# The second product of the scores over 128 rows in place of 96

**Profile.** One profiled execution on the slowest core, in us unless ns is written; L12 is line 12 of the kernel. 1 busy time (PEld: TensorE's weight loads), 2 busy tenths in 40 slices (PEclk: granted clock), 3 DMA queues, 4 the chain that ended last, 5 costly groups with the idle time before them and its releaser, 6 DMA issues.

```text
span 801.8 us, 27816 instructions
## 1 busy us (share of the span) xinstructions
PE 775.5 (97%) x11373; PEld 508.6 (63%) x11373; DVE 600.3 (75%) x1556; ACT 468.8 (58%) x811; POOL 619.9 (77%) x632
## 2 busy tenths in 40 slices
PE   6899999999999999999999999999999999889996
PEld 2255666566656665666566656665666678767774
DVE  4878787878787868687868786878687733686887
ACT  4346666665666666656665666666656683234553
POOL 6778899889989898899799889988999993113443
PEclk9789999999999999999999999999999999989999
DMA  4620404040404040404041304120423300000000
GB/s 145 134 62 2 95 2 104 2 94 2 104 2 94 2 104 3 93 13 93 2 95 27 79 2 94 41 65 8 88 52 76 102 3 2 2 2 2 15 14 27
DMA packets 18796, 39.00 MB, mean 49 GB/s; under 512 B 2720, under 2 KB 10304, under 8 KB 18560
## 3 DMA queue, kind: packets, MB, share of 16 engines
q1 hardware_dynamic: 16624, 35.68, 20.1%
q10 hardware_dynamic: 2064, 1.70, 0.7%
HBM read 5.53 MB, written 1.05 MB: 8 GB/s over the span
## 4 chain that ended last, share of the span: by engine, by line
PE 74%; issue 12%; POOL 8%; DVE 2%; DMA 1%; POOLq 0%; ACT 0%; DVEq 0%; ACTq 0%
PE bank L591 14%; PE bank L588 14%; PE bank L542 10%; PE bank L605 10%; PE bank L609 8%; PE bank L619 8%; POOL prob_lo L1330 4%; POOL prob_lo L1310 4%; PE bank L490 2%; PE bank L491 2%; PE bank L492 2%; PE bank L590 2%; PE bank L553 2%; DVE part_max L1006 1%; DMA ops<-max_rows 1%
## 5 line engine op out<-in xcount | busy, mean ns | idle before, releaser
L1310 POOL TENSOR_TENSOR prob_lo<-prob 128x512 f16<-128x512 f32 (+1 forms) x576 | 556.2, 993 | 72.0 <-ACT prob L839 69.5
L839 ACT ACTIVATE prob<-bank 128x512 f32<-128x512 f32 (+1 forms) x576 | 328.8, 573 | 227.9 <-PE bank L591 216.8
L1006 DVE TENSOR_REDUCE part_max<-bank 128x1 f32<-128x512 f32 x384 | 238.2, 682 | 50.7 <-PE bank L542 49.0
L588 PE MATMUL bank<-ops 128*128 128x512 f16 (+3 forms) x640 | 222.7, 348 | 0.2 <-DMA ops<-max_rows 0.2
L591 PE MATMUL bank<-ops 96*128 96x512 f16 (+3 forms) x640 | 220.9, 350 | 0.0
L605 PEld LDWEIGHTS bank<-v_ext,prob 128*128 128x128 bf16 x2176 | 128.1, 98 | 114.7 <-issue 33.9
L605 PE MATMUL bank<-v_ext,prob 128*128 128x65 f16 x2176 | 162.1, 194 | 0.7 <-ACT prob L839 0.7
L619 PE MATMUL bank<-v_ext,prob_lo 128*128 128x65 f16 x2176 | 160.2, 194 | 1.0 <-POOL prob_lo L1310 0.9
L609 PE MATMUL bank<-v_ext,prob 128*128 128x64 f16 x2176 | 160.4, 193 | 0.0
L1003 DVE CUSTOM_DVE_ANT_0 bank<-bank,wide_max 128x128 f32<-128x128 f32 (+3 forms) x256 | 117.9, 522 | 14.1 <-PE bank L542 12.5
L619 PEld LDWEIGHTS bank<-v_ext,prob_lo 128*128 128x128 f16 x2176 | 105.0, 98 | 1.4 <-POOL prob_lo L1310 1.3
(11 more groups left out here) (165 smaller groups left out, 1179.8 us busy)
## 6 DMA issues: line engine op xcount, KB each, us to landing
ops<-pair_qk SPq DMA_DIRECT2D x62, 256.0 KB, 4.3
ops<-pair_qk SPq DMA_DIRECT2D x15, 512.0 KB, 4.6
w2T<-pair_qk SPq DMA_DIRECT2D x8, 256.0 KB, 5.7
w1T<-pair_qk SPq DMA_DIRECT2D x7, 256.0 KB, 5.8
w_cur<-w_all ACTq DMA_DIRECT2D x7, 192.0 KB, 4.7
x_sb<-in_L_attn_x_dram SPq DMA_DIRECT2D x4, 256.0 KB, 4.4
oT<-in_L_attn_w_kv_up_dram SPq DMA_DIRECT2D x1, 1024.0 KB, 8.4
ops<-pair_qk SPq DMA_DIRECT2D x8, 128.0 KB, 2.9
```

What stands on the lines that cost most here:

```text
L588: nc.tensor.matmul(part, ops[h][:, KA, keys], ops[h][:, QA, qs], start=True, stop=False)
L839: nc.scalar.activation(prob[:, n % RING, 0:width], score_bank[n % 2][:, 0:width], ACT.Exp).then_inc(exps, 1)
L1006: ins = nc.vector.tensor_reduce(part_max[:, t, g:g + 1], src[:, 0:n], AX.X, ALU.max)
L1310: nc.gpsimd.tensor_tensor(prob_lo[:, n % RING, 0:width], src, hi_of(src), ALU.subtract).then_inc(lo_pool, 1)
```

**Old kernel.**

| what | value |
|---|---|
| median of 3 runs | 803.6 us (803.44 to 805.21) |
| the profiled execution | 803.56 us, its span 801.8 us |
| busy: TensorE matmul / weight load | 775.5 us (97%) / 508.6 us (63%) |
| busy: GpSimd / VectorE / ScalarE | 619.9 / 600.3 / 468.8 us |
| granted TensorE clock, mean of the span | 0.979 |
| granted clock, 0 to 40 / 40 to 120 us | 0.81 / 0.97 |
| granted clock, 120 to 665 / 665 to 802 us | 1.00 / 0.95 |
| TensorE in the chain that ended last | 74% of the span |
| L588 and L591 in that chain | 14% and 14% |

**Reference program.**

```python
latent_kv = x @ w_kv_down
kv = latent_kv @ w_kv_up
k, v = (kv[..., :HD], kv[..., HD:])       # HD = 16 * 64 here
q = (x @ w_q).reshape(Bx, Tx, 16, 64)
att = jnp.einsum('bqhd,bkhd->bhqk', q, k) * 64 ** (-0.5)
att = jnp.where(causal, att, -jnp.inf)
att = jax.nn.softmax(att, axis=-1)
y = jnp.einsum('bhqk,bkhd->bqhd', att, v).reshape(Bx, Tx, HD)
return y @ w_out
```

**Patch.** One constant is changed. The second product reads 128 rows of both operands; the zeros that the start writes reach from row 64 to row 127 of them, in place of row 64 to row 95. Row 64 is overwritten as before.

```diff
-KB = 96
+KB = P
 ...
 # where KB is used, unchanged
 last = nc.tensor.matmul(part, ops[h][0:KB, KBS, keys], ops[h][0:KB, QB, qs], start=False, stop=True)
 ...
 for h in range(2):
     nc.gpsimd.memset(ops[h][MROW:KB, QB, :], 0.0)
     settle(nc.gpsimd.memset(ops[h][MROW:KB, KBS, :], 0.0))
```

**Effect.** New time over old: 0.9961, so close to no change.

The kernel after the change takes 800.97 us, the median of 9 runs (799.30 to 803.01), against 803.68 us before, 9 runs (803.29 to 806.41): a ratio of 0.9961, with a 95% interval of 0.9949 to 0.9972. The profiled execution has a span of 799.0 us, where that of before has 801.8 us. So it is faster by 0.39%, and the prediction of no change missed.

The account below looks back on a forecast made before the run. The prediction took TensorE to bound the kernel where the change acts; matmuls, loads and fill summed to 0 us, at most some 1.3 us, giving 803.7 us, between 802.4 and 805.3 us.

Parts of the forecast that it names:

- TensorE bounds the scores: Between 40 and 665 us TensorE is busy nearly all the time; time gained or lost by 640 matmuls reaches the end.
- A 96-row matmul holds the pipeline for the same 0.22 us as a 128-row one: Second product of the scores, 512 columns: 0.22 us to the next start at 96 or 128 rows, so 0 us.
- The number of rows doesn't set the cost: Matmuls of the scores: the cost goes by columns, which stay, so more rows add no time; lengths are 0.38 us both.
- The weight loads differ by 2 ns and are hidden: Second product's loads: 98 ns at 128 rows, 96 ns at 96; hidden they add nothing, all exposed 1.3 us.
- The wider zero fill is hidden: At the start on GpSimd: 64 rows for 32; even four doubled fills, 7.2 us more, hide in 12.22 us idle.
- The strongest way to a slower end: Clock 0.97 from 40 to 665 us: about 16 us lost, end near 820 us; slower by over 0.2% had 0.09.

Follow-up runs that it names:

- a second time: The kernel after the change, without any edit, run once more against the kernel before: 800.42 us against 804.01 us, ratio 0.9964.

**Why the prediction was wrong.**

The change made the kernel 0.39% faster (ratio 0.9961, 0.9949 to 0.9972; a second time 0.9964, 0.9948 to 0.9980), and the main cause is this: **a matmul that follows one with another number of rows holds TensorE's pipeline a little longer, and the change takes two such changes of rows out of each of the 640 score blocks.** Between two landmarks 570 us apart (the third and the last of 32 transposes of the row maxima), at full clock and with TensorE busy nearly throughout, that is worth 1.82 us for 582 blocks, 3.1 ns each, and about 2.0 us over all 640. The rest of the difference lies outside that stretch and is taken up at the end of this section.

Point by point:

- *TensorE bounds the scores, so what one of the 640 matmuls gains or loses reaches the end nearly whole.* Right: the lead over the kernel before grows evenly, by 3.1 ns with each second product.
- *A 96-row matmul holds the pipeline for the same 0.22 us as a 128-row one, so the step costs by columns alone.* This is the step that failed: the sum had 0 us for the matmuls, and the steps out of the second product alone were 1.95 us shorter between the landmarks after the change. The two rows were compared at two decimals of a microsecond, where 640 matmuls make 6.4 us of each 10 ns. In the mean of all pairs the 512-column second product took 219.3 ns to the next 128-row matmul before and 215.3 ns after. The groups by line, which give nanoseconds, had the difference in them before the change: 382 ns for the 96-row product, 380 ns for the 128-row one.
- *The number of rows doesn't set the cost.* Taken alone it doesn't; a change of it from one matmul to the next does. With 65 rows in place of 96 the step was the same 219.3 ns and the stretch the same 569.9 us. With 96 rows in both products the second one went back to 215.0 ns where it stands behind the first (96 behind 96), and the first one, 96 behind 128, took 219.2 ns. Changes of rows put into another place, the products of the probabilities' rest with the values, cost there too: between the landmarks 1.33 us with all 2,176 of them at 96 rows, where they come in runs and the rows change once a run, and 3.12 us with every second one at 96 rows.
- The price of one excursion to fewer rows (down to 96 and back to 128), from the steps of before against after, matmul by matmul between the landmarks: 3.4 ns at the matmul with fewer rows, 3.1 ns at the first one back at 128 (435 of the 582; behind the others 64-row products follow), and 2.3 and 0.9 ns given back by the two behind that (215.0 ns at 512 columns, where 215.7 ns are usual). In sums these are 1.95, 1.36 and -1.34 us; with -0.15 us of all other steps they make up the 1.82 us. The weight load and the matmul behind it always change their rows together, so which of the two pays is not shown.
- *The weight loads differ by 2 ns and are hidden.* Right. The Trainium skill ("TensorE: Matmul & The Clock Gate", section "LDWEIGHTS (loading the stationary operand)") says that a load of 32 rows takes as long as one of 128. The trace agrees to a few nanoseconds, with medians of 93 ns at 64 rows, 96 ns at 96 and 97 or 98 ns at 128.
- *The wider zero fill is hidden.* Right: 64 rows took 1.80 us as 32 did, and the fill alone, with the product left at 96 rows, gave no gain (805.05 us against 804.02 us, and the stretch between the landmarks 569.94 us against 569.95 us). The 1 us that this kernel took longer lies ahead of that stretch and behind it, and its cause stays open.
- *The strongest way to a slower end is a lower clock with more rows.* It did not come: the granted clock was 1.00 from 60 to 640 us in every kernel.

The Trainium skill ("TensorE: Matmul & The Clock Gate", section "Why this matters for your kernels") says that a single matmul over 32 rows takes the time of one over 128. The trace agrees for matmuls that stand behind their like: 215.0 ns with 96 behind 96, 215.3 to 215.8 ns with 128 behind 128. The Trainium skill ("TensorEngine Tiling (Array Packing)", section "Key Properties") says that a change of the tiling mode drains TensorE. The trace shows a cost where the 64-row products of the maxima follow the second product: the step is 309 to 313 ns in place of 215 to 219, some 95 ns more. The change from 128 to 96 rows costs about a twenty-fifth of that.

What stays open is the other part, about 0.7 us of the 2.7 us between the medians in the first comparison and 1.6 us of 3.6 us in the second. It lies outside the long stretch. In the profiles of four kernels whose second product has fewer than 128 rows, the clock was 0.81 between 667 and 676 us, right behind the scores; in four profiles of three kernels with 128 rows there it was 1.00. Before, the stretch from 670.0 to 673.3 us was granted 0.50, the lower of the two levels (1.2 GHz of 2.4), with 31 matmuls in it where the kernel after has 63. From the last landmark to the end the four profiles with that drop took 165.1 to 166.2 us, and the four without it 163.5 to 164.6 us. How long TensorE was busy between 667 and 676 us differs little (7.2 to 7.5 us of the 9 with the drop and without it, and 8.57 us in one profile without it). Whether the rows decided that was not settled. Fewer rows somewhere are not enough, as both kernels with 96 rows in the products of the probabilities' rest kept the clock; nor does the plain time sort them: the last first product of the scores began at 666.0, 667.0, 667.3 and 668.6 us with the drop, and at 663.7, 665.1, 667.4 and 668.8 us without it. The clock is not the whole difference: runs at an equal mean clock of 0.984 to 0.985, on one chip, had spans of 800.9 us and more before, and of 799.3 us and less after.

**What to carry to other kernels.**

Where TensorE is the limit, keep the number of contraction rows the same from matmul to matmul: zeros that fill an operand up to 128 rows cost nothing that these traces show, in the matmul or in the load, and each excursion to fewer rows costs about 3 ns here, as measured with 65 and with 96 rows. If some products must have fewer rows, put them one behind the other, as the price is paid for each change and not for each matmul. For a change that acts on hundreds of instructions read nanoseconds (the mean of a group, or the distance between two landmarks in a busy stretch), as two decimals of a microsecond hide more than the whole effect.

**What was not expected of the hardware.**

A matmul that nothing was done to became slower because of the one ahead of it: when the products of the probabilities' rest were cut to 96 rows, the 128-row first product of the scores behind them took 219.9 ns a step, where it takes 215.9 ns behind 128 rows, both at 512 columns. The cost came on either change, down and back up, and was the same at 65 rows as at 96. And the stretch between two landmarks repeats far better than the whole time: 569.95, 569.94 and 569.86 us in three kernels with a 96- or 65-row second product (before, the wider fill alone, 65 rows), 568.13 and 568.07 us in two executions of the changed kernel, while the medians of whole kernels that share that stretch differ by over 1 us.
